# Two elementwise steps of the quantiser on ScalarE, three last normalisations on GpSimd, and a new instruction order on every engine

**Profiler page.** The page is one execution under the profiler, slowest core; times in us unless marked ns, Lnnn a source line. Parts: engine busy times, 40 slices in busy tenths (PEclk is TensorE's granted clock), DMA queues, the critical chain, the costliest instruction groups (busy, mean ns, idle before and its releaser), DMA issues.

```text
span 149.5 us, 2954 instructions
## 1 busy us (share of the span) xinstructions
PE 130.5 (87%) x951; PEld 94.5 (63%) x951; DVE 112.4 (75%) x370; ACT 102.5 (69%) x279; POOL 71.4 (48%) x76
## 2 busy tenths in 40 slices
PE   6999999999999998999978999999999982895520
PEld 2346875865877966787866977785775561564410
DVE  4065767789399966364799889888999999689970
ACT  0334663346643995999999969999888776569400
POOL 8200397013995322525072683478466624594230
PEclk9999999999999999999999999999999999559855
DMA  4999999999300000000000000000000000000013
GB/s 144 341 356 357 241 436 304 274 410 327 98 4 0 2 0 4 0 0 0 0 2 4 0 4 0 0 4 0 0 2 0 4 0 0 2 0 0 2 39 97
DMA packets 5409, 12.94 MB, mean 87 GB/s; under 512 B 1661, under 2 KB 3294, under 8 KB 4750
## 3 DMA queue, kind: packets, MB, share of 16 engines
q1 hardware_dynamic: 5102, 12.19, 24.9%
q10 hardware_dynamic: 288, 0.52, 1.1%
HBM read 12.25 MB, written 0.46 MB: 85 GB/s over the span
## 4 chain that ended last, share of the span: by engine, by line
PE 47%; DVE 26%; ACT 12%; issue 8%; DMA 2%; POOL 1%; SPq 0%; DVEq 0%; ACTq 0%; POOLq 0%
PE banks L319 8%; PE banks L625 6%; PE banks L470 5%; ACT lower L1119 5%; PE banks L460 4%; PE banks L493 4%; DVE big L1390 3%; PE banks L374 3%; PE banks L383 3%; PE banks L346 2%; PE banks L640 2%; DMA lower<-in_wqk 2%; ACT w_t L966 2%; DVE lower L1382 2%; PE banks L431 2%
## 5 line engine op out<-in xcount | busy, mean ns | idle before, releaser
L1119 ACT ACTIVATE lower<-lower,xmin 112x128 f32<-112x128 f32 x64 | 24.7, 390 | 1.9 <-DVE xmin L1560 1.9
L1879 POOL TENSOR_TENSOR lower<-lower,xrec 112x512 f32<-112x512 f32 x16 | 17.3, 1082 | 17.7 <-DVE xrec L1568 17.6
L933 ACT ACTIVATE lower<-banks 128x448 f32<-128x448 f32 (+3 forms) x38 | 18.3, 485 | 10.3 <-PE banks L374 3.9
L1560 DVE CUSTOM_DVE_ANT_0 lower<-banks,xmask 112x128 f32<-112x128 f32 x64 | 14.7, 285 | 5.4 <-PE banks L625 5.2
L1826 POOL TENSOR_TENSOR rstd<-veps,mhalf 112x1 f32<-112x1 f32 (+1 forms) x12 | 9.0, 750 | 18.5 <-DVE veps L1308 15.6
L625 PE MATMUL banks<-ka,big 128*112 128x128 f32 x128 | 17.1, 276 | 0.9 <-DVE big L1390 0.9
L625 PEld LDWEIGHTS banks<-ka,big 128*112 128x112 f32 x128 | 15.3, 177 | 2.5 <-issue 2.3
L319 PE MATMUL banks<-cst,lower 112*128 112x112 f32 (+1 forms) x104 | 15.2, 270 | 1.3 <-POOL lower L1879 0.9
L1842 POOL TENSOR_TENSOR big<-lower 64x448 f32<-64x448 f32 x8 | 10.8, 1347 | 10.8 <-DVE lower L1382 10.7
L470 PE MATMUL banks<-wvo,lower 128*112 128x256 f32 x64 | 15.1, 381 | 0.1
L319 PEld LDWEIGHTS banks<-cst,lower 112*128 112x128 f32 (+1 forms) x104 | 11.4, 140 | 5.8 <-issue 4.7
(11 more groups left out here) (149 smaller groups left out, 302.6 us busy)
## 6 DMA issues: line engine op xcount, KB each, us to landing
stage<-in_w_o SPq DMA_DIRECT2D x1, 2048.0 KB, 14.6
stage<-in_w SPq DMA_DIRECT2D x2, 1024.0 KB, 18.5
stage<-in_w_ukuv SPq DMA_DIRECT2D x2, 512.0 KB, 7.7
kv_t<-in_kv_win SPq DMA_DIRECT2D x1, 1024.0 KB, 8.3
kv_n<-in_w SPq DMA_DIRECT2D x1, 1024.0 KB, 23.2
stage<-in_w_uq SPq DMA_DIRECT2D x1, 768.0 KB, 6.3
lower<-in_x_t ACTq DMA_DIRECT2D x2, 256.0 KB, 3.6
lower<-in_wqk SPq DMA_DIRECT2D x2, 256.0 KB, 4.1
```

The lines of the kernel that those rows point to most:

```text
L933: return nc.scalar.activation(dst, src, ACT.Copy, scale=scale)
L1119: last = nc.scalar.activation(xprob[:, k % 4, i, :], xprob[:, k % 4, i, :], ACT.Exp, bias=xmin[:, k % 4, i:i + 1], scale=-1.0, accum_out=x ...
L1560: last = nc.vector.tensor_tensor_reduce(xprob[:, k % 4, i, :], bank[4 + k % 2][0:R, i * WIN:(i + 1) * WIN], xmask[:, k // 2, :], 1.0, -2.0 ...
L1879: g.tensor_tensor(xprob[:, k % 4, :, :], xprob[:, k % 4, :, :], xrec[:, k % 3, :].unsqueeze(2).broadcast_to([R, 4, WIN]), ALU.mult).then_i ...
```

**Timings so far.**

| what | value |
|---|---|
| time, median of 3 runs | 151.63 us (151.56 to 151.91) |
| the profiled execution: its time, its span | 151.42 us, 149.5 us |
| busy share: TensorE, VectorE, ScalarE, GpSimd | 87%, 75%, 69%, 48% |
| chain that ended last: TensorE, VectorE, ScalarE, issue | 47%, 26%, 12%, 8% |
| granted TensorE clock, mean of the run | 0.948 |

**Computes.**

```python
def _act_quant(x):
    scale = 127.0 / jnp.clip(jnp.max(jnp.abs(x), axis=-1, keepdims=True), 0.0001, None)
    y = jnp.clip(jnp.round(x * scale), -128, 127) / scale
    return x + jax.lax.stop_gradient(y - x)

def _linear_bit(x, w, g):
    xq = _act_quant(_rmsnorm(x, g))
    wq = _ternary_quant(w)
    return jnp.einsum('bsd,od->bso', xq, wq)
...
swish = jax.nn.silu(_linear_bit(x, w1, g1))
x_v = _linear_bit(x, w2, g2)
h = swish * x_v
return _linear_bit(h, w3, g3)
...
x = _layernorm(x + _L0_xattn_ref(...))
x = _layernorm(x + _L0_ffn_ref(...))
```

**Patch.** For tiles 0 to 2, the second half of quant_x and the first half of scale_h go from VectorE to ScalarE, and norm3 goes from VectorE to GpSimd. Tile 3 keeps its engines. Some semaphores become one per tile. The lists of all engines are put in a new order, from the first steps to the last; of that only the stretch at the end of cross-attention, and the part of ScalarE's list where the moved steps stand, are shown.

```diff
+POOL_NORMS = (0, 1, 2)
+SCALAR_X = (0, 1, 2)
+SCALAR_H = (0, 1, 2)
...
@@ ScalarE
+            def quant_x(t):
+                act.wait_ge(s_fx, t + 1)
+                nc.scalar.activation(xg[:, t % 2, 1, :], xg[:, t % 2, 1, :], ACT.Copy, bias=QMAGIC, scale=fs[:, t, 9:10]).then_inc(s_xq[t][1], 1)
...
             def scale_h(k):
-                t = k // 2
+                t, hf = k // 2, k % 2
                 act.wait_ge(s_qh, t + 1)
-                nc.scalar.activation(hg[:, t % 2, 1, 0:512], hg[:, t % 2, 1, 0:512], ACT.Copy, bias=QMAGIC, scale=fs[:, t, 26:27]).then_inc(s_hq[1], 1)
+                nc.scalar.activation(hg[:, t % 2, hf, 0:512], hg[:, t % 2, hf, 0:512], ACT.Copy, bias=QMAGIC, scale=fs[:, t, 26:27]).then_inc(s_hq[t][hf], 1)
...
@@ VectorE, quant_x
-                for g in range(2):
-                    nc.vector.tensor_scalar(xg[:, t % 2, g, :], xg[:, t % 2, g, :], f[:, 8 + g:9 + g], QMAGIC, ALU.mult, ALU.add).then_inc(s_xq, 1)
+                for g in range(1 if t in SCALAR_X else 2):
+                    nc.vector.tensor_scalar(xg[:, t % 2, g, :], xg[:, t % 2, g, :], f[:, 8 + g:9 + g], QMAGIC, ALU.mult, ALU.add).then_inc(s_xq[t][g], 1)
...
@@ GpSimd
+            def norm3(t):
+                g.wait_ge(s_rstd[2], t + 1)
+                g.tensor_scalar(yout[:, t, :], r3[:, t, :], mv[:, 2, t, 0:1], rstd[:, 2, t, 0:1], ALU.subtract, ALU.mult).then_inc(s_yo[t], 1)
...
                 root(2, 0)
+                norm3(0)
                 root(2, 1)
+                norm3(1)
                 root(2, 2)
+                norm3(2)
                 root(2, 3)
...
@@ TensorE, end of cross-attention
+                pe.wait_ge(s_xpt, 15)
+                xturn(15)
                 pe.wait_ge(s_xo, 7)
                 xvalues(14)
-                pe.wait_ge(s_xpt, 15)
-                xturn(15)
+                pe.wait_ge(s_xo, 8)
+                xvalues(15)
                 pe.wait_ge(s_xres, 3)
                 context_out(3, 0)
-                pe.wait_ge(s_xo, 8)
-                xvalues(15)
+                pe.wait_ge(s_xo, B + 1)
+                context_out(3, 1)
                 pe.wait_ge(s_take, 2)
                 turn_x(2)
-                pe.wait_ge(s_xo, B + 1)
-                context_out(3, 1)
                 pe.wait_ge(s_h, 4)
                 up(4, 3)
...
@@ ScalarE's list
                 square_h(3)
+                quant_x(2)
                 take_context_half(1)
+                scale_h(0)
+                scale_x2(1)
+                silu_table()
                 take_x(2)
-                tanh_w(5)
-                silu_table()
+                scale_h(1)
+                scale_h(3)
                 gate(4)
+                scale_h(2)
                 gate(5)
-                scale_x2(2)
-                scale_h(3)
                 take_x(3)
```

More of the change, by code:

```diff
@@ L228, in decoder @@
         s_xy, s_xres = sem("s_xy"), sem("s_xres")
[L229 to L232, removed]
+        s_fx, s_xqp, s_take, s_x2 = (sem(n) for n in ("s_fx", "s_xqp", "s_take", "s_x2"))
+        s_f, s_fh, s_eps, s_uv, s_th, s_h, s_hg, s_hsq, s_ms, s_rr3, s_qh, s_hqp, s_y3, s_r3 = (sem(n) for n in (
+            "s_f", "s_fh", "s_eps", "s_uv", "s_th", "s_h", "s_hg", "s_hsq", "s_ms", "s_rr3", "s_qh", "s_hqp", "s_y3", "s_r3"))
+        s_hq = [[sem(f"s_hq{t}_{i}") for i in range(2)] for t in range(RT)]
+        s_xq = [[sem(f"s_xq{t}_{i}") for i in range(2)] for t in range(RT)]
+        s_yo = [sem(f"s_yo{i}") for i in range(RT)]
         s_out = [sem(f"s_out{i}") for i in range(2)]
@@ L521, in _ @@
             unit(0)
+            pe.wait_ge(s_kblk[0], NJ)
+            prob_turn(0)
             pe.wait_ge(s_sub, 2)
             scores(2)
-            pe.wait_ge(s_kblk[0], NJ)
-            prob_turn(0)
             pe.wait_ge(s_qk[1], 1)
             unit(1)
+            pe.wait_ge(s_ue, 1)
+            prob_turn(1)
             pe.wait_ge(s_sub, 3)
             scores(3)
+            pe.wait_ge(s_v, 4)
+            values(0)
+            pe.wait_ge(s_pt, 1)
+            prob_turn(2)
+            values(1)
             pe.wait_ge(s_qk[0], 1)
             unit(2)
[L532 to L535, removed]
             pe.wait_ge(s_sub, 4)
             scores(4)
[L538 to L547, removed]
             pe.wait_ge(s_attn, 1)
@@ L551, in _ @@
             outside = pe.value_load(flag[0:1, 0:1])
+            pe.wait_ge(s_pt, 2)
+            prob_turn(3)
+            pe.wait_ge(s_ue, 2)
+            unit(3)
+            attn_turn(0)
             pe.wait_ge(s_pt, 3)
             prob_turn(4)
-            values(3)
+            pe.wait_ge(s_sub, 5)
+            scores(5)
+            pe.wait_ge(s_at, 1)
+            project(0)
             pe.wait_ge(s_ue, 3)
             v_heads(2)
[L557 to L560, removed]
+            values(3)
             pe.wait_ge(s_ue, 4)
@@ L588, in _ @@
             query(1)
+            pe.wait_ge(s_attn, 3)
+            values(6)
+            pe.wait_ge(s_qn, 1)
+            query(2)
             pe.wait_ge(s_pt, 6)
             prob_turn(7)
[L591 to L592 removed]
             pe.wait_ge(s_qi, 1)
             query(3)
[L595 to L596 removed]
+            values(7)
             pe.wait_ge(s_qi, 2)
             query(4)
[L599 removed]
+            pe.wait_ge(s_res, 3)
+            attn_turn(3)
             pe.wait_ge(s_qn, 2)
             query(5)
[L602 to L603 removed]
             pe.wait_ge(s_qi, 3)
@@ L611, in _ @@
             query(8)
+            pe.wait_ge(s_res, 4)
+            query(9)
+            pe.wait_ge(s_qi, 5)
+            unit(5)
+            pe.wait_ge(s_qi, 6)
+            query(10)
+            pe.wait_ge(s_qn, 4)
+            query(11)
+            latent_turn(1, bank[0])
             with pe.If(outside < 1):
@@ L670, in _ @@
                 xscores(3)
+                pe.wait_ge(s_qi, 8)
+                query(13)
+                pe.wait_ge(s_xmax, 3)
+                xscores(4)
                 pe.wait_ge(s_xpt, 1)
                 xturn(1)
[L673 to L676, removed]
+                pe.wait_ge(s_attn, 4)
+                xvalues(0)
                 pe.wait_ge(s_xmax, 4)
@@ L680, in _ @@
                 unit(8)
-                pe.wait_ge(s_attn, 4)
-                xvalues(0)
+                pe.wait_ge(s_xpt, 2)
+                xturn(2)
+                pe.wait_ge(s_qn, 5)
+                query(14)
                 pe.wait_ge(s_xmax, 6)
@@ L689, in _ @@
                 query(15)
-                pe.wait_ge(s_xpt, 2)
-                xturn(2)
+                pe.wait_ge(s_xpt, 3)
+                xturn(3)
                 pe.wait_ge(s_qi, 10)
                 query(16)
+                pe.wait_ge(s_xo, 1)
+                xvalues(2)
+                pe.wait_ge(s_qn, 6)
+                query(17)
+                pe.wait_ge(s_qi, 11)
+                query(18)
                 pe.wait_ge(s_ue, 9)
                 xscores(6)
-                pe.wait_ge(s_qn, 6)
@@ L697, in _ @@
[L697 to L703, removed]
+                pe.wait_ge(s_qi, 12)
+                query(19)
+                xvalues(3)
+                pe.wait_ge(s_qn, 7)
+                query(20)
+                pe.wait_ge(s_qi, 13)
+                query(21)
                 pe.wait_ge(s_ue, 10)
                 xscores(7)
-                pe.wait_ge(s_qi, 12)
@@ L719, in _ @@
                 context_out(0, 0)
-                pe.wait_ge(s_qn, 8)
-                query(23)
-                context_out(0, 1)
+                pe.wait_ge(s_xmax, 8)
+                xscores(9)
                 pe.wait_ge(s_xpt, 5)
                 xturn(5)
+                context_out(0, 1)
                 pe.wait_ge(s_xo, 2)
                 xvalues(4)
-                pe.wait_ge(s_xmax, 8)
-                xscores(9)
+                pe.wait_ge(s_xmax, 9)
+                xscores(10)
@@ L757, in _ @@
                 xvalues(8)
+                pe.wait_ge(s_xpt, 9)
+                xturn(9)
+                pe.wait_ge(s_xmax, 12)
+                xscores(13)
                 pe.wait_ge(s_xpt, 10)
                 xturn(10)
+                xvalues(9)
                 pe.wait_ge(s_h, 1)
                 up(1, 1)
-                xvalues(9)
                 pe.wait_ge(s_xpt, 11)
                 xturn(11)
+                pe.wait_ge(s_take, 1)
+                turn_x(1)
+                pe.wait_ge(s_xo, 5)
+                xvalues(10)
                 pe.wait_ge(s_xmax, 13)
                 xscores(14)
-                pe.wait_ge(s_take, 1)
-                turn_x(1)
+                xvalues(11)
                 pe.wait_ge(s_xmax, 14)
                 xscores(15)
-                pe.wait_ge(s_xo, 5)
-                xvalues(10)
+                pe.wait_ge(s_h, 2)
+                up(2, 2)
                 pe.wait_ge(s_xpt, 12)
                 xturn(12)
-                xvalues(11)
-                pe.wait_ge(s_h, 2)
-                up(2, 2)
                 pe.wait_ge(s_xres, 2)
@@ L1104, in _ @@
```

(162 more changed lines are left out.)

192 lines of the change are left out of this document (75 added, 117 removed).

**After the run.** Faster: a run takes 1.3% less time than it did.

The changed kernel takes 149.69 us (median; before 151.88 us in the same sessions). The ratio is 0.9866, with a 95% interval from 0.984 to 0.9892: about 2.0 us less. Ratios leave out executions more than 1.5% above the fastest of their kernel, so they differ a little from those of the medians. The profiled execution took 149.6 us, with a span of 147.7 us.

The account below looks back on a forecast made before the run. TensorE was taken to bound the kernel up to about 110 us, VectorE from there. Gains of 0.8 us (quant_x, context_out) and 0.6 us (scale_h), the rest about zero, sum to 1.4 us: 150.2 us, range 148.2 to 152.0 us.

Parts of the forecast that it names:

- Its picture of the end: From 110 us VectorE bounds the kernel, 9.40 of 10 us busy from 110 to 120; the change takes work from it there.
- the hidden quantiser: First half of scale_h, between two chain steps: 0.93 us on VectorE in tile 2, 0.72 us on ScalarE; gain 0.6 us.
- The 0.8 us for quant_x and for context_out of tile 3: Half of quant_x's 1.59 us leaves VectorE, context_out goes ahead of turn_x of tile 2; add2 of tile 3 follows it: 0.8 us.
- Zero for the stretch up to 110 us: TensorE bounds up to about 110 us; the new order wins or loses only tenths per ten microseconds, counted as zero.
- The normalisations: Three of 1.26 us bring next to nothing: the last waits for its root on GpSimd, VectorE did the others in idle time.
- ScalarE's queue: Six more steps up to 0.72 us precede take_x, gate, take_h; half of 4.3 us may delay TensorE: 152.4 us; slower 0.22.
- The clock: Part of the slower case: the granted clock, already 0.80, falls further in TensorE's gaps; kernel ends at 152.4 us; slower 0.22.

**Why the time came out as it did.**

The prediction was 1.4 us of gain, 2.0 us came. Its picture of the end holds: from 110 us on VectorE bounds the kernel, and what leaves VectorE's list there counts. Its terms were sized wrongly, two of them in opposite directions, so it is partly luck that the sum came as near as it did.

**The main cause is the hidden quantiser.** Three halves of scale_h left VectorE. With these alone put back into the changed kernel, at their old places in VectorE's list, it took 139.4 us from the first scores matmul to the end instead of 136.0 us: 3.3 us, more than the whole gain. On VectorE they took 1.48, 1.43 and 1.42 us there, since each came just behind a GpSimd multiplication and waited it out; alone such a half takes 0.48 us. On ScalarE a half takes 0.66 to 0.72 us, beside GpSimd too. The prediction priced this step at 0.6 us, from one half of 0.93 us in tile 2; in the kernel before the three took 1.22, 0.48 and 0.93 us.

The stretch that it shortens, from the turn of tile 3's quantised input to the turn of its hidden values, went from 13.21 to 11.21 us, 2.0 us. Of that 1.41 us are two halves of scale_h that VectorE no longer does. VectorE's idle time in the stretch fell from 1.99 to 0.42 us, but 1.0 us of this came back as a longer worth_x of tile 3, which now waits for GpSimd (1.24 us in place of 0.23 us).

It is the larger part and not the whole. By the profiles, the new order with none of the moves took 141.2 us from the first scores on; scale_h alone brings 2.8 us of that back, the other two moves alone 1.9 us, all together 5.2 us. With scale_h as the only move the kernel took 0.9975 of the time before, with an interval (0.9927 to 1.0024) that includes no change.

**The 0.8 us for quant_x and for context_out of tile 3, put ahead of a turn, did not come.** The step that failed: half of 1.59 us was taken for the half that left. The pair's 1.59 us was mostly the wait for GpSimd, and the half that stayed took 1.32 us; 0.27 us was saved. And add2 of tile 3 did not start when context_out was done, as the prediction had it. In either kernel context_out had ended 0.7 us or more before add2 began, and VectorE came to add2 from quant_x of tile 2 without waiting for another engine, in 4.45 us before and 4.19 us now. So context_out is not helped by its new place: with the two put back in the old sequence, turn_x of tile 3 came at 116.20 us after the first scores, against 116.21 us. add2 of tile 3, the head of the last chain, came 0.8 us later than before (112.49 against 111.69 us), where 0.8 us earlier was forecast. The 0.8 us are 0.35 us that add2 of tile 2 was behind already, and 0.7 us that gain_x of tile 2 lost beside GpSimd (1.60 us, where it took 0.91 us before), less the 0.27 us saved.

**Zero for the stretch up to 110 us hid shifts both ways.** At add2 of tile 0 the changed kernel was 1.1 us behind (77.27 against 76.19 us after the first scores), at add2 of tile 1 1.3 us ahead (88.85 against 90.16 us), at add2 of tile 2, just past 110 us, 0.35 us behind. Part of it is seen: one rounding of weights, one block's smallest values and one reduction of hidden values, done ahead of add2 of tile 1 before, stand behind it now; and the one half of quant_x of tile 1 that stayed took 1.32 us beside GpSimd, where the pair took 0.61 us. No run separated the rest.

**The normalisations were to bring next to nothing; they bring some tenths.** The prediction took a row of 1.26 us for the three that move; it holds those of tiles 1 to 3, and tile 3's stays where it is. Put back on VectorE with the half of quant_x, the first one held up add3 of tile 3 by 0.33 us. On GpSimd one takes 1.22 us against 0.41 us, and the last root waits about 0.2 us behind it. But the first three stores start earlier, at 139.2 to 143.5 us in place of 142.7 to 145.3 us, and the last one no longer follows close behind them: from the last normalisation to the end it is 3.24 us, where it was 3.76 us. In the four profiles with the norms on GpSimd this stretch is 2.73 to 3.24 us, in the four with the norms on VectorE 3.64 to 4.03 us.

**The danger that the prediction named, ScalarE's queue, is real.** With the same moves in the old order, the scale of tile 2 lay ready for 1.36 us before ScalarE came to it, and the stretch to the turn of the hidden values took 13.11 us, hardly less than 13.21 us. The new order puts scale_x2 behind it, and the wait is 0.54 us. The other way round, the new order with all moves undone is 3.2 us slower than before: neither part of the change gives the 2.0 us.

**The clock is not the main cause, but it may have a share.** It fell to 0.50 (the lower of the two levels, 1.2 GHz) from 128 to 134 us in the kernel before, and in the changed one only from 135 to 138 us, which looks like an explanation of its own. With 18 matmuls that nothing reads in the gap before it, the clock stayed up in the kernel before, each group of up of tile 3 ran in 1.03 us in place of 1.92 us, and the time was 1.0025 of before. VectorE gave it all back: two halves of scale_h now met GpSimd, 2.88 us in place of 1.41 us. With scale_h off VectorE the clock can count: with the half of quant_x and the normalisations put back alone, a profile with the clock at 0.50 through up of tile 3 was 1.0 us longer in that stretch than the changed kernel's at 1.00. That up to 1.0 us of the 2.0 us needs the clock up is thus possible and not shown. The prediction named the clock only as a way to lose.

The Trainium skill, in "Perfetto Trace Analysis", section "Optimizing Scalar/DVE Operations", advises moving work to ScalarE where VectorE is saturated, and warns that a move between VectorE and GpSimd may not help, as they share a port. Here the trace agrees: undoing the move to ScalarE cost 3.3 us, and in the move to GpSimd the arithmetic got three times longer (1.22 us against 0.41 us), with a gain mainly at the stores.

What stays open is how much belongs to the clock, of the 2.0 us and of the 2.4 us by which the profile was longer without the two smaller moves. By the timed ratios these are worth 1.7 us; by the profile without the 1.0 us, 1.4 us.

**What to carry to other kernels.**

A VectorE step that ends just after a GpSimd step, at three times its usual length, is a wait: here halving its work saved 0.27 us of 1.59 us, while a step moved to ScalarE, which GpSimd did not hold up, took its whole wait off VectorE. Price a move by the longest of its like in the trace where it will stand, and look at what stands ahead of it in the new engine's list. An order and a placement fit each other; judge neither from a run of one alone, and when a faster engine changes nothing, look for the wait that grew.

**What the runs showed of the hardware.**

The first matmul group does not run at one pace, and how long it runs slowly differs between executions. That group, 16 matmuls, took 6.32 us in the profile of the changed kernel and 8.68 us in that of the kernel before with only the moves made. Its loads landed at almost the same times in both, the last at 6.41 and 6.61 us, so it is not the weights that came late. The timeline and two windows of the one and then of the other:

```profile
4.88 6.32 PE L376 MATMUL banks<-lower 128*128 128x448 f32 x16 [0.52 <-DMA lower<-in_wqk]
...
5.00:7.00 2.00, 2.00 (x6) 1.07 (x7) 0.00 (x0) 0.66 (x1) 0.27 (x2) 1.00 1.04 380
7.00:9.00 2.00, 2.00 (x7) 1.05 (x6) 0.00 (x0) 0.00 (x0) 0.64 (x3) 1.00 1.01 405
```

```profile
4.96 8.68 PE L376 MATMUL banks<-lower 128*128 128x448 f32 x16 [0.60 <-DMA lower<-in_wqk]
...
5.00:7.00 2.00, 2.00 (x3) 1.13 (x4) 0.00 (x0) 1.20 (x1) 0.06 (x1) 1.00 0.97 348
7.00:9.00 2.00, 2.00 (x4) 0.82 (x3) 0.00 (x0) 0.00 (x0) 0.85 (x4) 1.00 1.01 405
```

TensorE is busy throughout in both, but with three and four matmuls in a window in place of six and seven: one takes 0.95 us up to about 9.8 us in the second profile, and 0.54 us after that and in the first. That is nearly the ratio of the groups of up of tile 3, 1.92 us at a granted clock of 0.50 and 1.03 us at 1.00. The windows read 1.00 all the same; but the profile's own record of the clock begins only at 5.0 us in the first and at 9.8 us in the second, where the pace is full, and what lies ahead of the record is counted as 1.00.

After this start, one program repeats itself closely: the kernel before, with and without the filled gap, reaches turn_x of tile 3 after 115.42 and 115.43 us. The scatter of the times, larger than many a change, comes in good part from the start, and a comparison from the first scores on leaves it out.

The clock did not follow the length of one gap: it fell after TensorE had been idle for 2.35 us (the changed kernel with scale_h as its only move), for 2.48 us (the changed kernel with no moves) and for 2.76 us (the kernel before), and held after 2.56 us (the moves in the old order) and 2.58 us (the changed kernel with turn_x of tile 2 put early). Even a VectorE step on two columns, worth_x of tile 3 in the changed kernel, took 1.24 us beside GpSimd's gain_h, where it took 0.23 us undisturbed before.
